# Attention in pairs of steps, eight slots for split probabilities, value products one unit later

**Profiler page.** One profiled execution on the slowest core, in us unless ns is written; L12 is line 12 of the kernel. 1 busy time (PEld: TensorE's weight loads), 2 busy tenths in 40 slices (PEclk: granted clock), 3 DMA queues, 4 the chain that ended last, 5 costly groups with the idle time before them and its releaser, 6 DMA issues.

```text
span 693.2 us, 11377 instructions
## 1 busy us (share of the span) xinstructions
PE 627.6 (91%) x3004; PEld 280.2 (40%) x3004; DVE 438.5 (63%) x1055; ACT 340.1 (49%) x690; POOL 409.8 (59%) x438
## 2 busy tenths in 40 slices
PE   5729989889999999999998779999999999999997
PEld 2314534334444444444443234444444444444453
DVE  5999897253444334755555989999999990000673
ACT  4514544233433332566667566667777663233132
POOL 4923134254455543178787878889898892548111
PEclk9958999899999999999999999999999999999999
DMA  8802034444444432179878999999999995325001
GB/s 327 356 0 76 10 76 99 93 140 148 137 122 136 143 105 96 52 179 180 208 165 221 180 160 172 175 179 175 174 176 174 175 175 106 101 81 183 0 1 61
DMA packets 200312, 95.62 MB, mean 138 GB/s; under 512 B 187962, under 2 KB 188090, under 8 KB 197341
## 3 DMA queue, kind: packets, MB, share of 16 engines
q1 hardware_dynamic: 197490, 90.49, 54.6%
q10 hardware_dynamic: 2795, 4.79, 2.2%
HBM read 48.03 MB, written 1.09 MB: 71 GB/s over the span
## 4 chain that ended last, share of the span: by engine, by line
PE 41%; DVE 19%; issue 16%; POOL 15%; DMA 4%; SPq 2%; ACT 2%; DVEq 1%; POOLq 1%; ACTq 0%
PE ps L265 13%; PE ps L267 13%; PE ps L266 13%; POOL hlr L1103 8%; POOL hlr L1023 4%; POOL wsp L1023 3%; DVE f32r L1385 3%; DVE st L1146 1%; DVE nw L1158 1%; DVE nw L1157 1%; DVE f32r L1162 1%; DMA wsp<-hlr 1%; DMA stage<-in_first_chunks 1%; DVE xT L1221 1%; SPq L314 1%
## 5 line engine op out<-in xcount | busy, mean ns | idle before, releaser
L1023 POOL TENSOR_TENSOR wsp<-stage,wsp 128x512 f16<-128x512 f32 (+1 forms) x93 | 134.5, 1469 | 136.2 <-ACT wsp L761 73.7
L905 ACT ACTIVATE f32r<-f32r,mneg 128x512 f32<-128x512 f32 x128 | 92.4, 722 | 61.1 <-DVE mneg L1385 59.8
L1023 POOL TENSOR_TENSOR hlr<-f32r,hlr 128x512 f16<-128x512 f32 x52 | 60.6, 1173 | 88.3 <-ACT hlr L814 55.0
L1103 POOL TENSOR_SCALAR hlr<-f32r,rinv 128x512 f16<-128x512 f32 x128 | 106.1, 829 | 0.0
L1396 DVE SCALAR_TENSOR_TENSOR hlr<-f32r,rinv,hlr 128x512 f16<-128x512 f32 x128 | 96.0, 750 | 13.0 <-POOL hlr L1103 8.7
L1385 DVE CUSTOM_DVE_ANT_0 f32r<-ps,nmask 128x512 f32<-128x512 f32 x128 | 87.5, 684 | 0.9 <-issue 0.6
L1102 POOL TENSOR_SCALAR rinv<-rinv 128x1 f32<-128x1 f32 x128 | 68.1, 532 | 23.3 <-DVE rinv L1390 11.7
L1354 DVE SCALAR_TENSOR_TENSOR f32r<-ps,par,f32r 128x512 f32<-128x512 f32 x18 | 13.5, 751 | 73.3 <-PE ps L267 60.9
L1304 DVE TENSOR_REDUCE ss<-f32r 128x4 f32<-128x512 f32 x48 | 32.9, 685 | 42.4 <-ACT f32r L802 42.3
L265 PE MATMUL ps<-q_sb 128*128 128x512 f16 x128 | 49.3, 385 | 10.1 <-POOL q_sb L1023 7.3
L265 PE MATMUL ps<-xT,wsp 128*128 128x512 f16 x144 | 55.9, 388 | 2.7 <-DVE stage L1346 2.7
(11 more groups left out here) (229 smaller groups left out, 1298.1 us busy)
## 6 DMA issues: line engine op xcount, KB each, us to landing
stage<-in_moe SPq DMA_DIRECT2D x18, 512.0 KB, 3.8
stage<-in_wq SPq DMA_DIRECT2D x8, 1024.0 KB, 5.2
stage<-in_wo SPq DMA_DIRECT2D x8, 1024.0 KB, 4.8
stage<-in_moe SPq DMA_DIRECT2D x18, 256.0 KB, 3.3
hlr<-gates_dram ACTq DMA_DIRECT2D x18, 256.0 KB, 3.2
k_sb<-in_wkv SPq DMA_DIRECT2D x3, 1024.0 KB, 18.8
stage<-in_first_chunks SPq DMA_DIRECT2D x4, 512.0 KB, 5.8
q_sb<-in_ctx_nat SPq DMA_DIRECT2D x1, 2048.0 KB, 14.9
```

Source lines behind the costliest of these rows:

```text
L905: act.activation(f32r[:, j % 4, :], f32r[:, j % 4, :], ACT.Exp, bias=mneg[:, j % 4:j % 4 + 1], scale=-1.0, accum_out=psum_col[:, j % 4:j % ...
L1023: return pool.tensor_tensor(dst_lo, src, dst_hi, ALU.subtract)
L1103: pool.tensor_scalar(hlr[:, j % 4, 0, :], f32r[:, j % 4, :], rinv[:, 0, j % 4:j % 4 + 1], PSCALE, ALU.mult, ALU.mult).then_inc(s_ph, 1)
```

**Old kernel.**

| | before |
|---|---|
| median of 3 executions | 695.01 us (694.28 to 697.63) |
| profiled execution, its span | 695.37 us, 693.2 us |
| TensorE, busy share of the span | 91% |
| VectorE, ScalarE, GpSimd, busy share | 63%, 49%, 59% |
| maximum of the first and of the last score pass read at | 377.1 and 569.4 us |
| score pass L1385, 128 of | 87.5 us, mean 684 ns |
| exponential L905, 128 of | 92.4 us, mean 722 ns |
| scaling of the inverse, GpSimd L1102, 128 of | 68.1 us, mean 532 ns |
| high half, GpSimd L1103, 128 of | 106.1 us, mean 829 ns, median 691 ns |
| low half, VectorE L1396, 128 of | 96.0 us, mean 750 ns |
| TensorE from 571 to 650 us | busy 78.87 of 79.00 us, 367 matmuls |

**Task.**

```python
q = (hidden_states @ q_proj_w.T).reshape(B, Q, 32, 128).transpose(0, 2, 1, 3)
k = (cross_attention_states @ k_proj_w.T)...   # 8 heads of 128, each for 4 query heads
v = (cross_attention_states @ v_proj_w.T)...
q, k = rmsnorm(q, q_norm_w), rmsnorm(k, k_norm_w)
scores = jnp.einsum('bhqd,bhkd->bhqk', q, k) * scale + attention_mask
attn = jax.nn.softmax(scores.astype(jnp.float32), axis=-1)
out = jnp.einsum('bhqk,bhkd->bhqd', attn, v)
return out.transpose(0, 2, 1, 3).reshape(B, Q, 32 * 128) @ o_proj_w.T
```

**Modification.** The steps go in pairs on VectorE: two low halves of the pair before last, one reciprocal of two columns for the last pair, two score passes. ScalarE, no longer GpSimd, scales the inverses, two columns at a time. The halves have eight slots, the four new ones in slot 1 of the staging buffer; so the weights of the output projection are staged in the other slot, and from the tenth group on only after the last transpose. TensorE's value products come four units after their scores instead of three, the residual product (the `negid` matmul) one unit later as well, and one more unit of them follows the loop. Left out below are the renumbered slots of the weight groups.

```diff
+        spare = stage[:, 1, :].bitcast(F16).rearrange("p (s l x) -> p s l x", s=4, l=2)
+
+        def halves(j):
+
+            return (hlr if j % 8 < 4 else spare)[:, j % 4, :, :]
+
+        def slot_of(n):
+
+            return n % 2 if n <= KVH else (n + 1) % 2
+
...
+                if read is not None:
+                    sp.wait_ge(s_pv, read)
                 sp.dma_start_transpose(pT[j // REP][:, slot, :, :].rearrange("p l (c q) -> p (l c) q", c=SC),
-                                       hlr[:, slot, :, :].rearrange("p l x -> p (l x)")).then_inc(s_pT[slot], 16)
+                                       halves(j).rearrange("p l x -> p (l x)")).then_inc(s_pT[j % 8], 16)
 
...
-                    prob_transpose(j, sp.to_reg(16 * g + j + 1))
-            for n in range(3, KVH):
-                sp.wait_ge(s_wql, 4 * (KVH + n - 1))
-                load(n % 2, wo[n], WG)
-            for s, src in enumerate((a_w, b_w)):
-                sp.wait_ge(s_wql, 4 * (2 * KVH + s - 1))
-                load(s, src, WG)
+                    prob_transpose(j, sp.to_reg(16 * g + j + 1), sp.to_reg(4 * g + j // REP - 3) if j % REP == 0 else None)
...
-            def values(w, gw, mw, c, wait_bank=True):
+            def values(w, pair, gw, mw, c):
 
                 if c == 0:
                     for h in range(REP):
-                        pe.wait_ge(s_pT[h], 16 * (w + 1))
-                    if wait_bank:
-                        pe.wait_ge(s_ol, w + 1)
+                        pe.wait_ge(s_pT[4 * (mw % 2) + h], 16 * (pair + 1))
+                    pe.wait_ge(s_ol, w + 1)
...
-            def attention(g, first):
+            def attention(g, turn):
                 for j in range(4 * REP):
-                    k = 16 * g + j
                     m, c = divmod(j, REP)
-                    if not first or j >= 4:
-                        scores(g, j, k, first)
-                    if c == 2 and not first:
-                        residual(4 * g + m - 4, m)
-                    if not first or m >= 3:
-                        values(4 * g + m - 3, g if m >= 3 else g - 1, (m - 3) % 4, c, not first)
+                    if turn > 0 or j >= 4:
+                        scores(g, j, 16 * g + j, turn == 0)
+                    if c == 2 and (turn > 1 or turn == 1 and m >= 1):
+                        residual(4 * g + m - 5, (m - 1) % 4)
+                    if turn > 0:
+                        values(4 * g + m - 4, 2 * g + m // 2 - 2, g - 1, m, c)
 
...
-            for w in (1, 2):
+            attention(1, 1)
+            with pe.Fori(2, KVH) as g:
+                attention(g, 2)
+            tail_unit = 4 * (KVH - 1)
+            for w in range(3):
                 for c in range(SC):
-                    values(4 * (KVH - 1) + w, KVH - 1, w, c)
-                residual(4 * (KVH - 1) + w - 1, w - 1)
+                    values(tail_unit + w, 2 * (KVH - 1) + w // 2, KVH - 1, w, c)
+                residual(tail_unit + w - 1, (w - 1) % 4)
             o_group(0, 0, True)
-            residual(4 * KVH - 2, 2)
+            residual(tail_unit + 2, 2)
             for c in range(SC):
-                values(4 * KVH - 1, KVH - 1, 3, c)
+                values(tail_unit + 3, 2 * KVH - 1, KVH - 1, 3, c)
 
...
+            def scaled_inverses(j, pair):
+                act.wait_ge(s_r0, pair + 1)
+                act.activation(rinv[:, 1, j:j + 2], rinv[:, 0, j:j + 2], ACT.Copy, scale=PSCALE).then_inc(s_sc, 1)
+
...
-                    if not first or j >= 3:
-                        exponentials(j, k)
+                    if j % 2 == 0 and (not first or j >= 2):
+                        scaled_inverses((j - 2) % 4, 8 * g + j // 2 - 1)
+                    exponentials(j, k)
...
-            def prob_hi(j, k, first):
-                summed, freed = k + 1, 4 * (k - j)
+            def prob_hi(j, v, first):
+                summed, freed = 4 * v + j // 2 + 1, 16 * v
                 if not first:
                     summed, freed = pool.to_reg(summed), pool.to_reg(freed)
-                pool.wait_ge(s_qT[j], 16 * KVH)
+                pool.wait_ge(s_qT[j % 4], 16 * KVH)
                 pool.wait_ge(s_r0, summed)
                 if not first:
                     pool.wait_ge(s_pT[j], freed)
-                pool.tensor_scalar(rinv[:, 1, j % 4:j % 4 + 1], rinv[:, 0, j % 4:j % 4 + 1], PSCALE, None, ALU.mult)
-                pool.tensor_scalar(hlr[:, j % 4, 0, :], f32r[:, j % 4, :], rinv[:, 0, j % 4:j % 4 + 1], PSCALE,
+                pool.tensor_scalar(halves(j)[:, 0, :], f32r[:, j % 4, :], rinv[:, 0, j % 4:j % 4 + 1], PSCALE,
                                    ALU.mult, ALU.mult).then_inc(s_ph, 1)
 
-            for j in range(4):
-                prob_hi(j, j, True)
-            with pool.Fori(1, 4 * KVH) as u:
-                for j in range(4):
-                    prob_hi(j, 4 * u + j, False)
+            for j in range(8):
+                prob_hi(j, 0, True)
+            with pool.Fori(1, 2 * KVH) as v:
+                for j in range(8):
+                    prob_hi(j, v, False)
 
...
-            def inverse_sum(j, k):
-                dve.wait_ge(s_e, k + 1)
-                dve.reciprocal(rinv[:, 0, j % 4:j % 4 + 1], psum_col[:, j % 4:j % 4 + 1]).then_inc(s_r0, 1)
-
-            def prob_lo(j, k, earlier=None):
+            def inverse_sums(j, pair):
+                dve.wait_ge(s_e, 2 * pair + 2)
+                dve.reciprocal(rinv[:, 0, j:j + 2], psum_col[:, j:j + 2]).then_inc(s_r0, 1)
+
+            def prob_lo(j, k, pair):
+                dve.wait_ge(s_sc, pair + 1)
                 dve.wait_ge(s_ph, k + 1)
-                if earlier is not None:
-                    dve.wait_ge(s_pT[j % 4], 16 * earlier)
-                dve.scalar_tensor_tensor(out=hlr[:, j % 4, 1, :], in0=f32r[:, j % 4, :], scalar=rinv[:, 1, j % 4:j % 4 + 1],
-                                         in1=hlr[:, j % 4, 0, :], op0=ALU.mult, op1=ALU.subtract).then_inc(s_pl, 1)
+                dve.scalar_tensor_tensor(out=halves(j)[:, 1, :], in0=f32r[:, j % 4, :], scalar=rinv[:, 1, j % 4:j % 4 + 1],
+                                         in1=halves(j)[:, 0, :], op0=ALU.mult, op1=ALU.subtract).then_inc(s_pl, 1)
 
             def attention(g, first):
-                for j in range(4 * REP):
-                    k = 16 * g + j
-                    m, hh = divmod(j, REP)
-                    masked_scores(j, k, m % QT_PER_B, first)
-                    if not first or j >= 1:
-                        inverse_sum((j - 1) % 4, k - 1)
-                    if not first or j >= 2:
-                        prob_lo((j - 2) % 4, k - 2, None if first and j < 6 else 4 * g + (j - 2) // REP)
+                for p in range(2 * REP):
+                    a, pair = 2 * p, 8 * g + p
+                    if not first or p >= 2:
+                        for j in range(2):
+                            prob_lo((a - 4 + j) % 16, 16 * g + a - 4 + j, pair - 2)
+                    if not first or p >= 1:
+                        inverse_sums((a - 2) % 4, pair - 1)
+                    for j in (a, a + 1):
+                        masked_scores(j, 16 * g + j, j // REP % QT_PER_B, first)
 
             attention(0, True)
             with dve.Fori(1, KVH) as g:
                 attention(g, False)
             end = 16 * KVH
-            inverse_sum(3, end - 1)
-            prob_lo(2, end - 2, 4 * KVH - 1)
-            prob_lo(3, end - 1, 4 * KVH - 1)
+            for j in range(2):
+                prob_lo(12 + j, end - 4 + j, 8 * KVH - 2)
+            inverse_sums(2, 8 * KVH - 1)
+            for j in range(2):
+                prob_lo(14 + j, end - 2 + j, 8 * KVH - 1)
 
```

More of the change, by code:

```diff
@@ L227, in xattn_ffn_kernel @@
         s_r0 = sem("s_r0")
+        s_sc = sem("s_sc")
         s_ph = sem("s_ph")
@@ L230, in xattn_ffn_kernel @@
         s_pv = sem("s_pv")
-        s_pT = [sem(f"s_pT{h}") for h in range(REP)]
+        s_pT = [sem(f"s_pT{h}") for h in range(2 * REP)]
         s_oh = sem("s_oh")
@@ L335, in load_group @@
             def load_group(n):
-                sp.wait_ge(s_wql, 4 * (n - 1))
-                load(n % 2, wq[n] if n < KVH else wo[n - KVH], WG)
+                sp.wait_ge(s_wql, 4 * (n - 1) if n <= KVH else 4 * n)
+                load(slot_of(n), wq[n] if n < KVH else wo[n - KVH], WG)
             load_group(2)
@@ L344, in _, with prob_transpose @@
                     q_transpose(n, t)
-                if n + 4 < KVH + 3:
+                if n + 4 <= KVH:
                     load_group(n + 4)
-            def prob_transpose(j, split):
+            load_group(KVH + 1)
+            def prob_transpose(j, split, read=None):
                 slot = j % 4
@@ L359, in _ @@
                 for j in range(4 * REP):
-                    prob_transpose(j, sp.to_reg(16 * g + j + 1))
-            for n in range(3, KVH):
-                sp.wait_ge(s_wql, 4 * (KVH + n - 1))
-                load(n % 2, wo[n], WG)
-            for s, src in enumerate((a_w, b_w)):
```

(65 more changed lines are left out.)

**Predicted.** It took a GpSimd-VectorE ring to bound attention: a pair at 2.97 to 3.0 us saves 0 to 2 us over 128 steps, against 2.6 us of moved matmuls and perhaps 1 us of start, end and code: 697 us, range 688 to 708.

**Outcome.** The edit saved 1.0% of the run time.

The changed kernel takes 688.69 us (median of 4 executions, 687.87 to 689.97), the kernel before 695.34 us in the same comparison: 0.990 of it, 95% interval 0.988 to 0.992. The forecast was 697 us and no change. The profiled execution has a span of 686.1 us, 7.1 us less than before.

The account below looks back on a forecast made before the run.

Parts of the forecast that it names:

- The ring between GpSimd and VectorE: In attention: low half 0.75 us with GpSimd's one-column multiplication standing still, then high half 0.69 us; sets the 1.50 us step.
- the price of the end: Behind attention: 12 matmuls moved there cost 2.6 us more; start, end and longer code may add 1 us.
- What goes out mostly lay in the shadow of the low half.: In attention: GpSimd's removed one-column multiplication (68 us) mostly ran beside VectorE's low half; 0 to 2 us gained over 128 steps.
- A pair costs 2.97 to 3.0 us.: In attention after the change: reciprocals, two high halves, then two waiting low halves; 1.49 to 1.50 us a step.
- the handover: Between high and low halves, which exclude each other: low halves wait; only two or three overlaps of 0.08 us a pair.
- TensorE doesn't set the step: In attention: later value products free TensorE (busy 89.3 of 96.0 us) from a wait, but it isn't what bounds the step.
- The case that the prediction named for the other side: In attention: cheaper handover, pair at VectorE's bare 2.8 us, 1.40 a step, 13 us less, about 685 us; chance of faster 0.27.
- 12 matmuls behind the attention, 2.6 us; start, end and longer code 1 us.: Behind attention: later value products move 12 matmuls there at 0.215 us each, 2.6 us more; the rest may add 1 us.

**Why the prediction was wrong.**

The forecast was 697 us, no change; the change took 1.0% off, to 688.7 us. The ring between GpSimd and VectorE that the prediction named did set the step before. In that ring GpSimd scales the inverse of a sum (one column), GpSimd writes the high half of a step's probabilities, and VectorE writes the low half; high and low halves hold each other up. What failed is the worth of what leaves the ring, and the price of the end.

1. **"What goes out mostly lay in the shadow of the low half."** This is the step that failed, and what it put at almost nothing is the main cause of the result. GpSimd's one-column scaling stood still beside VectorE's low half, 0.75 us instead of 0.20, so the prediction took it as free. But it stood in front of the high half in GpSimd's order, so the high half could not use that time. With only the scaling moved to ScalarE, in the old order of single steps, the high half ended 0.56 us after the low half and not 0.73 us, the steady step fell from 1.50 to 1.44 us, and the kernel took 0.992 of its time before, against 0.990 for the whole change. With the scaling put back into the changed kernel, where it again stands in front of the high halves, a pair of steps took 2.97 us instead of 2.81, 9.5 of the 13.4 us that the score passes had gained were gone, and the kernel took 0.997. The trace of before held a hint, in the one step out of four in which the scaling came just ahead of the low half (460.32 us, 0.21 us long):

```profile
458.74 0.75 DVE L1396 SCALAR_TENSOR_TENSOR hlr<-f32r,rinv,hlr 128x512 f16<-128x512 f32 x1
...
460.35 0.75 DVE L1396 SCALAR_TENSOR_TENSOR hlr<-f32r,rinv,hlr 128x512 f16<-128x512 f32 x1 [0.18 <-POOL hlr L1103]
...
460.50 1.16 POOL L1103 TENSOR_SCALAR hlr<-f32r,rinv 128x512 f16<-128x512 f32 x1
...
461.70 0.75 DVE L1396 SCALAR_TENSOR_TENSOR hlr<-f32r,rinv,hlr 128x512 f16<-128x512 f32 x1
```

There, too, the high half began beside the low half and ended 0.56 us after it, and the next low half came 1.35 us later and not 1.52 us. It is no more than a hint, as the step ahead of it had taken 1.61 us. The prediction read the length of the operation and not the place where the next instruction could have begun.

2. **"A pair costs 2.97 to 3.0 us."** The sum was 0.31 us from the reciprocals (VectorE's inversion of the sums) to the high halves, two high halves, two low halves, less two or three overlaps of 0.08 us; as it stands it gives 2.95 to 3.03 us. A pair took 2.81 us. The terms up to the high halves' end were right: they started 0.31 us after the reciprocals and took 1.36 us. The mis-sized term is the handover. Low halves that start 0.22 us before the high halves end lose nothing (1.42 us for two), and those that start 0.38 us or 0.53 us before lose 0.16 or 0.32 us; the next reciprocals start 0.07 us before the low halves end. 0.31, 1.36 and 1.42 us less 0.22 and 0.07 are 2.80 us. From the end of the high halves to the next reciprocals it is 1.13 to 1.15 us, where the sum left 1.28 to 1.31. With the scaling put back, 0.18 us more on GpSimd, the same ring gave 2.97 us: what was forecast for the pair without the scaling is what a pair takes with it. The Trainium skill, SBUF — State Buffer, section "Who interferes with whom", says that a VectorE instruction with two SBUF inputs contends with a GpSimd instruction that reads SBUF, for a port pair that is an exclusive lock, and that the order of issue decides which of them blocks. The trace agrees, except that the first 0.2 us of the second instruction cost nothing here.

3. **"TensorE doesn't set the step", and the ring does.** The first half was right: TensorE was busy 99% of the steady stretch after the change, and yet made a step in 1.35 us in the last kernel told in this point. After the change the ring is one of several limits at almost the same place. With one transposing DMA for two steps the score passes took 178.8 us; with half of the high halves left out on top of that still 177.8 us; and with ScalarE's copy of the output's high half moved from between the two exponentials of a pair to behind the second as well, 170.5 us, at TensorE's full occupation. So with half of the high halves left out, ScalarE's order, exponential, output copy, exponential, and 0.04 us later the reciprocals, holds the step in every other pair. In the changed kernel itself that order and the delayed low halves end within 0.1 us of each other there (458.96 and 459.04 us), and which of them holds the step isn't shown. The case that the prediction named for the other side, VectorE near its bare pace at 1.40 us a step and 13 us less, is what happened inside attention.

4. **"12 matmuls behind the attention, 2.6 us; start, end and longer code 1 us."** The matmuls took 2.8 us, as forecast, but they don't come on top in full: once the transposes weren't late, the way from the last score pass to the product with the output weights was only 1.0 us longer than before (6.0 and 5.0 us). What the sum didn't have is the DMA queue. Each transpose takes 1.25 us to issue, and 16 in a row came 1.44 us apart without waiting for anybody; before, at 1.50 us a step, the queue kept up (its last issue ended 1.4 us behind the last low half), and at 1.41 us a step it ends 7 us behind. TensorE then stood still for 2.9 and 1.4 us in front of the last value units (before 0.3 us), and ran at 1.2 GHz for eight matmuls after the first gap, 1.5 us more. The last score pass came 13.1 us earlier on the clock of the span, the product with the output weights only 7.1 us. With one transpose for a pair, the same bytes in half as many issues, the kernel took 682.35 us, 0.981 of before; with other work put into the gap 684.11 us. So some 5 us of the loss are late transposes, and not fixed work.

So the outcome in one line: with the one-column operation out of GpSimd's way the step of the changed kernel went from 1.51 to 1.41 us on average, 13.4 us in all, and behind attention late transposes took 5 us and one more unit of matmuls 1 us of it back. Neither part of the change gives this alone. In the profiled executions the scaling alone took 5.0 us off the score passes, the pairs, eight slots and later value products without it 3.9 us, and all of them 13.4 us. That four slots held the scaling alone to the queue's pace (1.44 us) fits these numbers, but more slots by themselves weren't tried, and what each of the three others adds isn't shown. In the times the scaling alone and the whole change can't be told apart (0.990 to 0.994 and 0.988 to 0.992), because the end lost again what the step had gained.

**What to carry to other kernels.**

When two engines block each other, don't ask how long an instruction stood still, but what it kept from standing in its place: take it out of the order and write down when the next one starts. Before a step is shortened by a tenth, list every other pace in it, the issue queue of the DMAs among them; a queue that keeps up at 1.50 us a step can be the limit at 1.41, and more slots hide that only until the end, where the backlog is waited for. Here a DMA that carries two steps at once was worth 6.3 us (688.7 to 682.4 us), while half of GpSimd's high halves left out on top of it gave no clear gain (681.6 us). Work that needs none of the late data belongs into the gap.

**What the runs showed of the hardware.**

- The issue of a transposing DMA took 1.25 us on its queue for 256 KB; one of 512 KB 1.6 to 2.0 us (medians by destination), and it landed 4.4 us after issue instead of 3.3 us. Half as many issues relieve the queue although each is longer.
- A score pass began 0.24 us after reciprocals that had waited for the exponentials (458.99 and 459.23 us), and 0.07 us after those that followed the low halves without a wait (461.80 and 461.87 us). What makes the difference isn't shown.
- After 2.9 us without work TensorE's granted clock was 0.50 for the next 2.9 us.
